# The two expert rows of a token side by side, one fetch for a group, and the refill of empty rows moved to ScalarE's queue

**Trace summary.** How to read it: one execution, slowest core, us unless ns; L and a number is a source line. 1 busy time by engine, 2 the same in 40 slices (tenths; PEclk the granted TensorE clock), 3 DMA queues, 4 the chain that set the end, 5 groups by cost and what they waited for, 6 DMA issues and landing times.

```text
span 1271.8 us, 28863 instructions
## 1 busy us (share of the span) xinstructions
PE 1006.3 (79%) x9560; PEld 782.4 (62%) x9560; DVE 744.1 (59%) x2060; ACT 699.8 (55%) x2110; POOL 757.3 (60%) x1122
## 2 busy tenths in 40 slices
PE   2798988888889872999995679868888733999991
PEld 0455555545455531999994357656666633999991
DVE  1477777777677832444443268758887842444444
ACT  1377776767667641655552446646656531555550
POOL 6754455656566226565554567859998653655661
PEclk9999999999999975999997669879888966999996
DMA  7999970000000002666675999950000003667767
GB/s 262 389 389 389 320 256 12 12 9 12 15 12 13 8 18 84 183 193 198 189 202 190 382 390 389 396 93 16 12 17 18 18 30 110 196 193 199 202 174 198
DMA packets 121849, 203.15 MB, mean 160 GB/s; under 512 B 13280, under 2 KB 67224, under 8 KB 121574
## 3 DMA queue, kind: packets, MB, share of 16 engines
q1 hardware_dynamic: 107750, 182.25, 44.2%
q0 software_dynamic: 9728, 16.95, 3.9%
q10 hardware_dynamic: 4224, 2.10, 0.6%
HBM read 76.72 MB, written 127.65 MB: 161 GB/s over the span
## 4 chain that ended last, share of the span: by engine, by line
PE 28%; POOL 24%; issue 18%; SPq 11%; DVE 11%; ACT 3%; DMA 3%; POOLq 1%; another core or an unknown queue 0%; ACTq 0%; DVEq 0%
POOL rows_out L781 13%; SPq L408 6%; SPq L718 5%; PE bank L983 4%; PE bank L1326 4%; PE bank L1365 4%; PE bank L1286 3%; POOL rows_in L637 3%; POOL SETTLE L780 3%; PE bank L1307 2%; PE bank L1281 2%; DMA PT<-rows_out 2%; DVE NMP L1521 2%; PE bank L1344 2%; DVE NMP L1517 1%
## 5 line engine op out<-in xcount | busy, mean ns | idle before, releaser
L806 ACT ACTIVATE QT<-bank,B 128x128 f32<-128x128 f32 x704 | 201.1, 368 | 184.0 <-PE bank L829 102.9
L1464 ACT ACTIVATE PT<-bank 128x512 f32<-128x512 f32 x320 | 187.6, 602 | 77.2 <-PE bank L1307 75.3
L781 POOL DMA_INDIRECT rows_out<-Y,XI x176 | 174.7, 993 | 90.0 <-POOL SETTLE L780 81.8
L829 PE MATMUL bank<-XIT,PT 128*128 128x128 f32 x1408 | 191.2, 280 | 2.1 <-issue 1.0
L840 PE MATMUL bank<-W,QT 128*128 x1408 | 186.6, 275 | 1.4 <-ACT QT L806 1.4
L829 PEld LDWEIGHTS bank<-XIT,PT 128*128 128x128 f32 x1408 | 173.6, 194 | 5.1 <-issue 2.7
L924 POOL TENSOR_TENSOR PT<-PT 128x512 f32<-128x512 f32 x128 | 157.2, 1260 | 26.1 <-ACT PT L1026 25.8
L840 PEld LDWEIGHTS bank<-W,QT 128*128 128x128 f32 x1408 | 171.0, 192 | 2.2 <-issue 2.0
L637 POOL DMA_INDIRECT rows_in<-XG,POS x128 | 126.8, 990 | 48.9 <-issue 37.5
L1326 PE MATMUL bank<-KT,QT 48*128 48x384 bf16 (+3 forms) x512 | 123.3, 312 | 7.1 <-DVE PX L1519 2.3
L1519 DVE TENSOR_REDUCE PX<-bank 128x4 f32<-128x512 f32 x128 | 88.1, 690 | 67.4 <-PE bank L1307 66.5
(11 more groups left out here) (195 smaller groups left out, 2054.3 us busy)
## 6 DMA issues: line engine op xcount, KB each, us to landing
rows_in<-XI SPq DMA_DIRECT2D x32, 3120.0 KB, 30.1
PT<-in_w_dram SPq DMA_DIRECT2D x176, 256.0 KB
XI<-rows_in SPq DMA_DIRECT2D x176, 65.0 KB
W<-in_w2pack_dram SPq DMA_DIRECT2D x4, 1536.0 KB, 14.9
PT<-rows_out SPq DMA_DIRECT2D x24, 256.0 KB, 6.6
rows_in<-XI SPq DMA_DIRECT2D x2, 1560.0 KB, 32.3
rows_out<-Y,XI POOLq DMA_INDIRECT x176
X<-in_h_dram SPq DMA_DIRECT2D x8, 256.0 KB, 5.2
```

What stands on the lines that cost most here:

```text
L781: pool.indirect_dma_start(out=rows_out, out_offset=bass.IndirectOffsetOnAxis(ap=XI_I[:, u, D + 1:D + 2], axis=0), in_=Y[:, u % 4, :], in_o ...
L806: a = act.activation(HT[:, u % 2, c, :], psH[u % 2][:, c * P:(c + 1) * P], ACT.Gelu, bias=B1[:, bass.ds(e * FC + c, 1)])
L829: mm = pe.matmul(psH[u % 2][:, c * P:(c + 1) * P], W1[:, u, c * P:(c + 1) * P], XIT[:, u % 2, :], start=True, stop=True)
L1464: act.activation(PT[:, m % PT_SLOTS, :], psB[m % 2][:, :], ACT.Exp, scale=float(D) ** -0.5).then_inc(exp_done, 1)
```

**Timings so far.**

- median of 3 runs: 1275.5 us (1270.52 to 1282.2)
- profiled execution: 1273.55 us, span 1271.8 us, mean granted clock 0.908
- busy: PE, VectorE, ScalarE, GpSimd: 1006.3, 744.1, 699.8, 757.3 us
- second attention stage, from the first fetch to its last scatter: about 685 to 1064 us
- second expert stage: about 1064 to 1248 us
- last combine and output: about 1248 to 1272 us

**Reference program.**

```python
def ffn(x, gate_w, gate_b, w1, b1, w2, b2):         # 24 experts, two for each token
    topk_val, topk_idx = lax.top_k(x @ gate_w + gate_b, 2)
    gates = softmax(topk_val)
    h = gelu(einsum('bsd,edf->besf', x, w1) + b1)   # 128 -> 512
    y = einsum('besf,efd->besd', h, w2) + b2        # 512 -> 128
    return sum_over_the_two(gates * y) + x

x = x + attn_a(layernorm(x))          # causal, 16 heads of 8, scores over 512 tokens
x = x + ffn(layernorm(x))
x = x + attn_b(layernorm(x))          # 16 x 16 scores among the heads of one token
x = x + ffn(layernorm(x))
```

**Modification.** In `rows_out` the two result rows of a token now lie next to each other (row 2t + k in place of 4096k + t), so a group is fetched by one DMA with pieces of 1 KB, where there were two DMAs with pieces of 512 bytes; the buffer's layout and `combine` follow. In `ph` 0 SyncE issues the fetches alone; in `ph` 1 ScalarE issues all of them, where SyncE and ScalarE had one half each. The empty rows for the second expert stage are no longer issued by SyncE between the fetches: ScalarE issues one chunk after its work of the slots 0, 6, 12 and 18 of the second attention.

```diff
+EMPTY_AT = (0, 6, 12, 18)
...
-        YC = in_keys.rearrange("p (a k t d) -> p a k t d", a=4, k=2, t=GT)
+        YC = in_keys.rearrange("p (a t k d) -> p a t k d", a=4, k=2, t=GT)
...
-        rows_out_v = rows_out.rearrange("(k t p) d -> p k t d", p=P, k=2)
+        rows_out_v = rows_out.rearrange("(t p k) d -> p t k d", p=P, k=2)
...
-            pool.iota(DEST[:, :, :], pattern=[[P, TILES], [TOKENS, 2]], base=0, channel_multiplier=1).then_inc(f_const, 1)
+            pool.iota(DEST[:, :, :], pattern=[[2 * P, TILES], [1, 2]], base=0, channel_multiplier=2).then_inc(f_const, 1)
...
-        def empty_rows(sp, ph, c):
+        def empty_rows(eng, ph, c):
...
-        def fetch(eng, ph, g, k):
+        def fetch(eng, ph, g):
...
-            eng.dma_start(YC[:, 4 - buffers + g % buffers, k, :, :],
-                          rows_out_v[:, k, g * GT:(g + 1) * GT, :]).then_inc(f_yc[ph][g % buffers], 16)
+            eng.dma_start(YC[:, 4 - buffers + g % buffers], rows_out_v[:, g * GT:(g + 1) * GT]).then_inc(f_yc[ph][g % buffers], 16)
...
             for g in range(GROUPS):
-                fetch(sp, ph, g, 0)
                 if ph == 0:
-                    fetch(sp, ph, g, 1)
-                    if 1 <= g <= GROUPS // 2:
-                        sp.wait_ge(f_refill, 2)
-                        empty_rows(sp, 1, g - 1)
+                    fetch(sp, ph, g)
                 if ph == 1 and g >= SEND_LAG:
                     send_group(g - SEND_LAG)
...
                 for g in range(GROUPS):
-                    fetch(act, ph, g, 1)
+                    fetch(act, ph, g)
...
-            eng.wait_ge(f_yc[ph][par], (g - par) * (32 // buffers) + 32)
-            eng.tensor_tensor(y[:, 0], y[:, 0], y[:, 1], ALU.add).then_inc(f_ysum, 1)
+            eng.wait_ge(f_yc[ph][par], (g - par) * (16 // buffers) + 16)
+            eng.tensor_tensor(y[:, :, 0], y[:, :, 0], y[:, :, 1], ALU.add).then_inc(f_ysum, 1)
             eng.wait_ge(f_ysum, n + 1)
-            eng.tensor_tensor(x, x, y[:, 0], ALU.add).then_inc(f_done, 1)
+            eng.tensor_tensor(x, x, y[:, :, 0], ALU.add).then_inc(f_done, 1)
...
+            def slot_end(T, s, g):
+                slot(T, s, g)
+                if T in EMPTY_AT:
+                    act.wait_ge(f_refill, 2)
+                    empty_rows(act, 1, EMPTY_AT.index(T))
+
             normalize(0, 0, 0)
-            over_eights(slot)
+            over_eights(slot_end)
```

More of the change, by code:

```diff
@@ L407, in empty_rows @@
             for e in range(0, NE, 6):
-                sp.dma_start(places[e:e + 6, c * chunk:(c + 1) * chunk, :].rearrange("e (p a) w -> p e (a w)", p=P),
+                eng.dma_start(places[e:e + 6, c * chunk:(c + 1) * chunk, :].rearrange("e (p a) w -> p e (a w)", p=P),
                              XI[:, :, :].rearrange("p a w -> p (a w)").unsqueeze(1).broadcast_to([P, 6, STEP * ROW_W])
@@ L411, in empty_rows @@
             if c == GROUPS // 2 - 1:
-                sp.dma_start(places[:, TOKENS:REGION, :].rearrange("e p w -> p e w")[:, 0:NE],
+                eng.dma_start(places[:, TOKENS:REGION, :].rearrange("e p w -> p e w")[:, 0:NE],
                              XI[:, 0:1, :].broadcast_to([P, NE, ROW_W])).then_inc(f_empty[c], 16)
                 if ph == 0:
-                    sp.dma_start(rows_in[DUMMY:DUMMY + P, :], XI[:, 0, :]).then_inc(f_empty[c], 16)
+                    eng.dma_start(rows_in[DUMMY:DUMMY + P, :], XI[:, 0, :]).then_inc(f_empty[c], 16)
         def emptied(eng, ph, c):
```

**Effect.** The edit cost 3.0% of the run time.

The kernel after takes 1314.11 us (median of 10 runs, 1306.15 to 1316.97) against 1274.89 us before: slower by 2.97%, ratio 1.0297 (95% interval 1.0265 to 1.033). The profiled execution has a span of 1311.2 us against 1271.8 us, 39.4 us more.

What follows compares the result with a forecast made beforehand. The prediction placed the effect in the second attention stage and the last combine: -33 (fetches) + 48 (ScalarE's blocks) - 4 (end) = +11 us, or 1286, shaded to 1284 us; range 1248 to 1302 us, 8 times in 10.

Steps and rivals of the forecast that it cites:

- ScalarE would stand still in the issue: Second attention stage: ScalarE, issuing the refill between tiles, stands still if its queue takes descriptors at SyncE's pace.
- The size of the blocks: Second attention stage: ScalarE stands still about 14.83 us in three refill chunks and 22 us in the last.
- 3 to 5 us of each block would be absorbed: Second attention stage: ScalarE's copies run about a tile ahead of GpSimd's products, leaving 11 + 11 + 9 + 17 = 48 us lost.
- the fetches would come in time: Second attention stage: with the refill in another queue, nearly all of GpSimd's 33.5 us of waits for fetches vanishes.
- this would give back their whole wait: Second attention stage: removing GpSimd's four waits for fetches, 33.5 us, was counted as minus 33 us.
- The end, the last combine: Last combine: half as many pieces of twice the size cut the fetch waits, giving back 3 to 4 us in all.

**Why the prediction named the right side and missed the size.**

The forecast was 1284 us, a loss of about 9 us; measured were 1314.11 us, a loss of 39, outside the range of 1248 to 1302 us. The main cause: the change moved the issue of the refill (52 MB of empty rows) to ScalarE, which computes in the second attention, and ScalarE stands still while its queue takes a chunk of four DMAs: 14.1, 12.1, 14.4 and 14.2 us. The second attention stage, from VectorE's first reduce of the head products to its last, lost all of that, where I had taken 19 of 67 us to be absorbed. With the same refill in the same queue, but one DMA for each tile, each issue took 0.4 us and the kernel 1260.34 us; with pauses of 4 times 12.23 us in ScalarE added to that, without any burst of DMAs, it took 1317.91 us. With the refill alone put back into SyncE's queue it took 1275.79 us, 0.9983 of before (0.9933 to 1.0033).

Point by point:

- **That ScalarE would stand still in the issue: right.** The trace of before showed it on SyncE: 14.83 us for a chunk on a fresh queue. On ScalarE the first two DMAs of a chunk were issued in 0.38 and 0.57 us, the third in 4.62 and the fourth in 8.71 us: it looks as if the queue lets two in and then issues at the pace at which earlier ones drain (3.1 MB at the 390 GB/s that the DMA engines moved during the blocks take 8.0 us). The Trainium skill, page "Perfetto Trace Analysis", section "DMA Instruction — HWDGE (DVE, Sync)", says that the record of such a DMA runs until its descriptors are generated, and that the DMA engines may begin before that when there are more descriptors than the buffer holds; the trace agrees that the record is not the transfer, as the first DMA's lasts 0.38 us and such a DMA lands 22.3 us after its issue (median). The Trainium skill, page "DMA: Bandwidth & Descriptors", section "Issuing engines are not separate DMA queues", calls the sequencer's time to initiate a DMA "usually small relative to the DMA itself". Here it was not small for a chunk: 14.1 us for a chunk of 12.5 MB, which at 390 GB/s takes 32 us.
- **The size of the blocks: a little too long.** I took 15 us for three and 22 us for the last, 67 us in all; it was 54.8 us, and half of the difference is the small-piece DMA behind the last chunk, issued in 1.48 us on ScalarE's queue where it had taken 7.62 us behind SyncE's backlog.
- **That 3 to 5 us of each block would be absorbed: wrong.** I argued that ScalarE's copies run about a tile ahead of GpSimd's products, and made 48 us of the 67 (for the third block I took 6 us off, more than the 3 to 5 that I had named). The stage of the kernel after is 57.7 us longer than that of the kernel with one DMA for each tile (341.85 against 284.13 us), for 54.8 us of blocks; pauses of 48.9 us cost 54.4 us. Nothing was absorbed. A tile of lead does not help when the engine that stops is in the loop of each tile: GpSimd's products wait for its copies (63.8 us between 684 and 865 us, 22.1 before), TensorE for its copies too (up to 13.1 us at a time) and VectorE once for its exponentials (10.7 us). Nor was anything made good later: behind the first block the tiles followed in 7.30, 7.30 and 9.26 us, with one DMA for each tile in 7.29, 7.30 and 9.27 us, and in that stretch TensorE was busy 36.76 of 38.90 us.
- **That the fetches would come in time: right; that this would give back their whole wait: wrong.** GpSimd's 33.5 us of waiting for fetches did vanish, but with one refill DMA for each tile the stage gained 16.9 us (301.06 to 284.13), so this term was taken at twice its size. Behind the fetches another wait had been hidden: VectorE needs the gate's matmul of the routing, and before the change it came to it late, held up by the very same fetch. At the first two routed groups it now waits 7.93 and 5.32 us, where it did not wait before, and up to tile 18, which comes after all four waits for fetches, 27.6 us are gained. From there on 10.7 us are lost, 6.2 of them in two intervals of a tile, 11.60 us each in place of 8.41 and 8.59, in which TensorE is busy 11.23 us at a granted clock of 0.58 and 0.57 in place of 0.89 and 0.86. Such an interval of 11.60 us stands in the kernel after too (from tile 23 to 24); why the clock stays low there in one kernel and not in another, no run shows.
- **The end, the last combine: right in direction, 3 to 4 us forecast, 1.2 us measured.** From the last scatter to the end it takes 25.6 us before and 24.4 after. The wait for the first fetch was 0.7 us shorter; for the later ones the DMA engines were busy 0.96 before and 0.93 after, so half as many pieces could give little.

The terms as measured are - 16.9 us for the fetches, + 57.7 for the blocks and - 1.2 for the end. The first two are both taken from the kernel with one DMA for each tile, so they make up the stage's 40.8 us whatever that kernel took; the second expert stage was 1.5 us shorter, the first of the reduces came 1.2 us later, and the spans differ by 39.4 us. The forecast had - 33, + 48 and - 4. All three erred to the same side, by 16, 10 and 3 us.

That the fall of TensorE's granted clock adds to the loss was a rival of mine after the result. In each block TensorE idles and the clock goes to 0.50 (from 2.4 to 1.2 GHz), and the first matmuls behind it take nearly twice as long (3.78 us for 16 behind the third block, in place of 2.05). With 48 matmuls, whose results nobody reads, put into each gap the mean clock over the second and third block was 0.92 and 0.85 in place of 0.68 and 0.59, but the stage took 345.8 us, against 344.3 us for the kernel after on the same chip. Over one of the four blocks, the third, 3.1 us came back, over the others nothing beyond half a microsecond. That is about as much as the third block costs beyond ScalarE's stop (17.0 against 14.4 us); why the second and fourth cost 2 us more than the stop (14.0 against 12.1, 16.2 against 14.2 us) is open.

**What to carry to other kernels.**

In this kernel a bulk DMA belonged in the queue of a compute engine only in portions that the queue takes at once; read from the trace how many are issued in under a microsecond, and spread the rest over the loop. One DMA after each tile in place of four after every sixth turned a loss of 3.0% into a gain of 1.4% (0.9858, four runs, interval 0.9752 to 0.9964).

A wait in the list is not what its removal gives. The first wait for a fetch, 14.3 us, gave 14.3 and, two tiles on, 4.6 us more: there TensorE, which had been idle in that wait, took 11.90 us for the tile at a granted clock of 0.50, and without the wait 7.29 us at 1.00. The third, 5.4 us, gave nothing (23.14 us for its two tiles with it, 25.55 without), as the gate's matmul behind it had only seemed early, and TensorE came to it at a granted clock of 0.50. So look in the same tile for what the waiting engines would meet next. And a stop of an engine in a loop that each tile goes round is to be counted whole, unless a row shows the others with idle time to make it good: here the pauses of 48.9 us cost 54.4 us.

**What the hardware showed that I had not expected.**

Keeping TensorE's granted clock up through a gap of 11 us brought 3.4 us over four blocks, although the matmuls behind the gap ran at nearly half speed otherwise. Where TensorE is busy for nearly a whole tile, in contrast, the lower clock goes with 11.60 us for the tile in place of 8.4 to 8.6. And the DMA engines, busy at 1.01 to 1.03 with the refill, did not slow VectorE's reduce, which took 2.25 to 2.29 us with the refill running and without it, and the same 52 MB spread over 16 tiles left the stage shorter than before.
